# First strip in two column halves, second batch tile turned early, replicated loads as single transfers

### Which function is being tuned?

```python
e = stack([tbl_f[ids[:, f]] for f in range(32)], axis=1)      # [512, 32 fields, 32 dims]
x0, prev, outs = e, e, []
for W in (filter_0, filter_1):           # [1, 32*32, 128] and [1, 32*128, 128]
    z = einsum('bhd,bmd->bhmd', x0, prev)
    z = z.reshape(b, h * m, d)
    prev = relu(einsum('bpd,pn->bnd', z, W[0]))
    outs.append(prev)
pooled = sum(concatenate(outs, axis=1), axis=-1)              # [512, 256]
h = concatenate([pooled, dense_ctx], axis=1)
h = maximum(h @ W_top1 + b_top1, 0)
h = maximum(h @ W_top2 + b_top2, 0)
y = h @ W_top3
```

### What does the change do?

Strip 0 is still loaded whole, but its products, its layer 0, its rounding and its low remainders are made in two halves of 256 columns, each with PSUM banks of its own for the replicas and for the sums, so the first quads for ScalarE need half 0 alone. Tile 1 is turned right behind layer 0 of strip 0, into another PSUM bank, and copied to the space of `h1` instead of `xt`; its store is issued behind the loads of strip 1, as before, but without the loads of the tower's weights between them, which now come behind the loads of strip 6. The four replicas of `x_four` come in one transfer rather than four, and the three of the far shift in one rather than three. All sixteen copies of tile 1's factors move from ScalarE to VectorE. ScalarE's copy of the replicas of strip 2 moves from slot 11 of step -1 to slot 1 of step 0. GpSimd issues 26 gathers ahead of its additions rather than 24, and then 0, 3 and 3 rather than 4, 4 and 2 ahead of the first three pairs. New semaphores go with the new steps. The diff, cut to its core:

```diff
@@ -67,22 +67,24 @@
-XS_AHEAD = 7
-EARLY = 24
+XS_BY_VEC = 16
+EARLY = 26
 GATHERS = 2
-CATCH_UP = 2
+FIRST_GATHERS = (0, 3, 3)
+HALF_COLS = COLS // 2
+TOP_STRIP = 6
...
-FIRST_TURN_SLOT = 7
 FOUR_SLOT = 11
+SECOND_FOUR = (0, 1)
 FIRST_FOUR_SLOT = 8
...
@@ -228,8 +238,8 @@
-        FOUR_DMAS = SHIFTS // ST
-        SHIFT_DMAS = SHIFTS // ST + FAR_ROWS // FIELDS
+        FOUR_DMAS = 1
+        SHIFT_DMAS = SHIFTS // ST + 1
...
-        turn_steps = {tile.strip - 3: t for t, tile in enumerate(tiles) if t > 0}
+        turn_steps = {tile.strip - 3: t for t, tile in enumerate(tiles) if t > 1}
+        store_strips = {tile.strip: t for t, tile in enumerate(tiles) if t > 0}
...
-        def turn_bank(first, last):
-            return act_sums[:, 0] if (first, last) == (0, 1) else ps0[:]
+        def turn_bank(t, first):
+            if t == 1:
+                return vec_sums[:, 1]
+            return act_sums[:, 0] if (t, first) == (0, 0) else ps0[:]
+
+        def turned(t):
+
+            return h1[:, 0, 0:tiles[1].strips * P].rearrange("p (k c) -> p k c", c=P) if t == 1 else xt
+
+        def half_cols(h):
+            return slice(h * HALF_COLS, (h + 1) * HALF_COLS)
+
+        four_banks = [vec_sums[:, 2, 0:HALF_COLS], ps_four[:, 0:HALF_COLS]]
+        sum_banks = [vec_sums[:, 3, 0:HALF_COLS], ps0[:, 0:HALF_COLS]]
+
+        def wait_factors(engine, t):
+
+            if t == 0:
+                engine.wait_ge(xs_ready, copies[0])
+            else:
+                engine.wait_ge(xs_ready, copies[t] - XS_BY_VEC)
+                engine.wait_ge(xs_by_vec, XS_BY_VEC)
...
-                more = GATHERS + (2 if p < CATCH_UP else 0)
+                more = FIRST_GATHERS[p] if p < len(FIRST_GATHERS) else GATHERS
...
-                                 xt[:, first:last, f2 * rows:(f2 + 1) * rows]).then_inc(stored, DMA)
+                                 turned(t)[:, first:last, f2 * rows:(f2 + 1) * rows]).then_inc(stored, DMA)
...
+            def load_top():
+                for m in range(M1):
+                    rows = slice(m * GROUP, m * GROUP + CTX)
+                    sp.dma_start(ctx_sb[rows], dense_t).then_inc(top_in, DMA)
...
                     sp.wait_ge(z_ready, PIECES * (a - 1))
                 at = x_rows[a, 0:1, :]
-                for sq in range(SHIFTS // ST):
-                    rows = slice(sq * FIELDS, (sq + 1) * FIELDS)
-                    sp.dma_start(x_four[rows, s], bass.AP(at.tensor, at.offset, [[COLS, FIELDS], [1, COLS]]),
-                                 ).then_inc(four_in[s], DMA)
+                sp.dma_start(x_four[:, s], bass.AP(at.tensor, at.offset, [[0, SHIFTS // ST], [COLS, FIELDS], [1, COLS]]),
+                             ).then_inc(four_in[s], DMA)
                 load_near(a)
-                for copy in range(FAR_ROWS // FIELDS):
-                    rows = slice(copy * FIELDS, (copy + 1) * FIELDS)
-                    sp.dma_start(x_shift[rows, s, FAR],
-                                 bass.AP(at.tensor, at.offset + SHIFTS * COLS, [[COLS, FIELDS], [1, COLS]]),
-                                 ).then_inc(shift_in[s], DMA)
+                sp.dma_start(x_shift[0:FAR_ROWS, s, FAR],
+                             bass.AP(at.tensor, at.offset + SHIFTS * COLS,
+                                     [[0, FAR_ROWS // FIELDS], [COLS, FIELDS], [1, COLS]]),
+                             ).then_inc(shift_in[s], DMA)
...
@@ -387,23 +427,15 @@
             load_shift(1)
-            for m in range(M1):
-                rows = slice(m * GROUP, m * GROUP + CTX)
-                sp.dma_start(ctx_sb[rows], dense_t).then_inc(top_in, DMA)
...
             for a in range(2, STRIPS):
 
-                turn = turn_steps.get(a - 3)
-                if turn is not None:
-                    sp.wait_ge(x_copied, turn + 2)
-                    store_x(turn, 0, tiles[turn].strips, x_stored, parts(tiles[turn]))
+                t = store_strips.get(a)
+                if t is not None:
+                    sp.wait_ge(x_copied, t + 2)
+                    store_x(t, 0, tiles[t].strips, x_stored, parts(tiles[t]))
                 load_shift(a)
+                if a == TOP_STRIP:
+                    load_top()
...
-                if t > 0:
+                if t > 1:
 
                     act.wait_ge(first_stored, FIRST_STORES * DMA)
                     act.wait_ge(x_stored, stores[t - 1] * DMA)
-                nc.scalar.copy(xt[:, first:last], turn_bank(first, last)[:, first * P:last * P].rearrange("p (k c) -> p k c", c=P)
+                nc.scalar.copy(turned(t)[:, first:last], turn_bank(t, first)[:, first * P:last * P].rearrange("p (k c) -> p k c", c=P)
                                ).then_inc(x_copied, 1)
...
-                    act.wait_ge(xs_ready, copies[home[c]])
+                    wait_factors(act, home[c])
...
-                    if a == 0 and XS_AHEAD <= slot < copies[1] - copies[0]:
-                        take_xs(1, slot)
                     if slot in XS_SLOTS and factors is not None and factors > 1:
                         take_xs(factors, XS_SLOTS.index(slot))
-                    if slot == (TURN_SLOT if a >= 0 else FIRST_TURN_SLOT) and turn is not None:
+                    if slot == TURN_SLOT and turn is not None:
                         copy_x(turn, 0, tiles[turn].strips)
                     if slot == (FAR_HIGH_SLOT if a >= 0 else FIRST_FAR_HIGH_SLOT) and a + 2 < STRIPS:
                         far_high(a + 2)
                     if a == -1 and slot == FIRST_FOUR_SLOT:
                         copy_four(1)
-                    if slot == FOUR_SLOT and a + 3 < STRIPS:
-                        copy_four(a + 3)
+                    if (a, slot) == SECOND_FOUR or slot == FOUR_SLOT and 3 <= a + 3 < STRIPS:
+                        copy_four(max(2, a + 3) if slot == FOUR_SLOT else 2)
                     if a == STRIPS - 1 and slot == EARLY_TURN_SLOT:
...
             act.wait_ge(first_stored, FIRST_STORES * DMA)
-            for sq in range(SHIFTS // ST):
-                rows = slice(sq * FIELDS, (sq + 1) * FIELDS)
-                act.dma_start(x_four[rows, 0], bass.AP(at.tensor, at.offset, [[COLS, FIELDS], [1, COLS]]),
-                              ).then_inc(four_in[0], DMA)
-            for copy in range(FAR_ROWS // FIELDS):
-                rows = slice(copy * FIELDS, (copy + 1) * FIELDS)
-                act.dma_start(x_shift[rows, 0, FAR],
-                              bass.AP(at.tensor, at.offset + SHIFTS * COLS, [[COLS, FIELDS], [1, COLS]]),
-                              ).then_inc(shift_in[0], DMA)
+            act.dma_start(x_four[:, 0], bass.AP(at.tensor, at.offset, [[0, SHIFTS // ST], [COLS, FIELDS], [1, COLS]]),
+                          ).then_inc(four_in[0], DMA)
+            act.dma_start(x_shift[0:FAR_ROWS, 0, FAR],
+                          bass.AP(at.tensor, at.offset + SHIFTS * COLS,
+                                  [[0, FAR_ROWS // FIELDS], [COLS, FIELDS], [1, COLS]])).then_inc(shift_in[0], DMA)
             for part_of in range(XS_EARLY, copies[0]):
                 take_xs(0, part_of)
-            copy_four(0)
-            for part_of in range(XS_AHEAD):
-                take_xs(1, part_of)
-            far_high(0)
-            take_cur0(0)
+            act.wait_ge(four_in[0], FOUR_DMAS * DMA)
+            nc.scalar.copy(four_banks[0], x_four[:, 0, half_cols(0)]).then_inc(first_four_ready, 1)
+            nc.scalar.copy(four_banks[1], x_four[:, 0, half_cols(1)]).then_inc(four_ready, 1)
+            act.wait_ge(first_z_ready, 2)
+            nc.scalar.copy(far[:, half_cols(0)], far_whole[:, half_cols(0)]).then_inc(first_far_hi_ready, 1)
+            act.wait_ge(z_ready, 2)
+            nc.scalar.copy(far[:, half_cols(1)], far_whole[:, half_cols(1)]).then_inc(far_hi_ready, 1)
+            act.wait_ge(first_l0_done, 1)
+            nc.scalar.activation(cur0_hi[:, 0, half_cols(0)], sum_banks[0], ACT.Relu).then_inc(first_hi_ready, 1)
+            act.wait_ge(l0_done, 1)
+            nc.scalar.activation(cur0_hi[:, 0, half_cols(1)], sum_banks[1], ACT.Relu).then_inc(cur0_hi_ready, 1)
+            copy_x(1, 0, tiles[1].strips)
             for a in range(-1, STRIPS):
                 step(a)
...
-                    dve.wait_ge(xs_ready, copies[home[a]])
+                    wait_factors(dve, home[a])
...
-            for piece in range(PIECES):
-                product(0, piece)
-            far_low(0)
-            take_cur0(0)
-            add(acc0, acc0_done, 0, ps0[:])
+            def half_products(h, four_copied, made):
+                cols = half_cols(h)
+                dve.wait_ge(shift_in[0], SHIFT_DMAS * DMA)
+                dve.wait_ge(four_copied, 1)
+                for piece in range(PIECES):
+                    if piece == 1:
+                        nc.vector.tensor_tensor(z[0:FAR_ROWS, FAR, cols], x_shift[0:FAR_ROWS, 0, FAR, cols],
+                                                four_banks[h][0:FAR_ROWS], ALU.mult).then_inc(made, 1)
```

(68 more changed lines are left out.)

### Where does the old version spend its time?

The page is one execution under the profiler, slowest core; times in us unless marked ns, Lnnn a source line. Parts: engine busy times, 40 slices in busy tenths (PEclk is TensorE's granted clock), DMA queues, the critical chain, the costliest instruction groups (busy, mean ns, idle before and its releaser), DMA issues.

```text
span 891.2 us, 13402 instructions
## 1 busy us (share of the span) xinstructions
PE 857.3 (96%) x3484; PEld 649.3 (73%) x3484; DVE 752.4 (84%) x2299; ACT 664.4 (75%) x2229; POOL 723.4 (81%) x452
## 2 busy tenths in 40 slices
PE   0779999999999999999999999999999999999998
PEld 0357777777777777777777777777777777777874
DVE  2248999988989999888998989888999889899883
ACT  3568787777877788777877778777888778777752
POOL 6669989888888888888889888888898767777770
PEclk9989999999999999999999999999999999999999
DMA  5870631106330442306330153305412063200000
GB/s 148 185 171 3 149 79 42 33 20 140 71 72 3 91 98 43 71 4 157 70 72 4 42 118 71 72 4 131 89 38 43 12 142 69 69 1 0 1 1 0
DMA packets 43249, 58.59 MB, mean 66 GB/s; under 512 B 23748, under 2 KB 31396, under 8 KB 39077
## 3 DMA queue, kind: packets, MB, share of 16 engines
q1 hardware_dynamic: 38453, 55.15, 26.5%
q0 software_dynamic: 4096, 2.11, 1.9%
q10 hardware_dynamic: 624, 0.49, 0.3%
HBM read 54.56 MB, written 3.15 MB: 65 GB/s over the span
## 4 chain that ended last, share of the span: by engine, by line
PE 93%; SPq 2%; DMA 2%; POOL 1%; issue 1%; ACT 0%; DVE 0%; ACTq 0%
PE vec_sums L727 13%; PE vec_sums L728 13%; PE vec_sums L729 13%; PE act_sums L727 13%; PE act_sums L729 13%; PE act_sums L728 13%; PE ps L717 12%; DMA x_rows<-xt 1%; PE ps L721 1%; POOL emb L286 1%; PE vec_sums L832 1%; SPq L331 1%; DMA emb<-table,ids_sb 0%; PE ps L710 0%; SPq L339 0%
## 5 line engine op out<-in xcount | busy, mean ns | idle before, releaser
L455 ACT ACTIVATE scaled<-act_sums,xs 128x128 f32<-128x128 f32 x2048 | 584.9, 369 | 170.3 <-PE act_sums L729 169.1
L642 DVE SCALAR_TENSOR_TENSOR cur<-vec_sums,xs,cur 128x128 f32<-128x128 f32 x1920 | 522.7, 341 | 37.0 <-PE vec_sums L729 35.4
L298 POOL TENSOR_TENSOR scaled<-scaled 128x1024 f32<-128x1024 f32 x192 | 461.3, 2403 | 96.3 <-ACT scaled L455 91.0
L727 PE MATMUL vec_sums<-w_lo,cur_hi 128*128 128x512 f32 x512 | 251.4, 491 | 0.3 <-DVE cur L642 0.3
L727 PE MATMUL act_sums<-w_lo,cur_hi 128*128 128x512 f32 x512 | 202.4, 395 | 7.5 <-ACT scaled L455 5.9
L729 PE MATMUL act_sums<-w_hi,cur_lo 128*128 128x512 f32 x512 | 200.3, 391 | 0.0
L728 PE MATMUL vec_sums<-w_hi,cur_hi 128*128 128x512 f32 x512 | 200.3, 391 | 0.0
L729 PE MATMUL vec_sums<-w_hi,cur_lo 128*128 128x512 f32 x512 | 200.3, 391 | 0.0
L728 PE MATMUL act_sums<-w_hi,cur_hi 128*128 128x512 f32 x512 | 200.0, 391 | 0.0
L286 POOL DMA_INDIRECT emb<-table,ids_sb x128 | 124.6, 973 | 34.2 <-issue 25.7
L717 PE MATMUL ps<-z,w 128*128 128x512 f32 x256 | 131.3, 596 | 2.6 <-DVE z L574 2.6
(11 more groups left out here) (69 smaller groups left out, 321.2 us busy)
## 6 DMA issues: line engine op xcount, KB each, us to landing
x_shift<-x_rows SPq DMA_DIRECT2D x128, 256.0 KB
x_four<-x_rows SPq DMA_DIRECT2D x124, 64.0 KB, 2.0
x_shift<-x_rows SPq DMA_DIRECT2D x93, 64.0 KB
x_rows<-xt SPq DMA_DIRECT2D x21, 128.0 KB
emb<-table,ids_sb POOLq DMA_INDIRECT x128, 2.5
scaled<-w SPq DMA_DIRECT2D x4, 512.0 KB, 6.2
wt<-W_top SPq DMA_DIRECT2D x2, 512.0 KB, 4.8
w0a<-w_wide SPq DMA_DIRECT2D x4, 64.0 KB
```

Of the source, the lines that this page charges most:

```text
L298: nc.gpsimd.tensor_tensor(total, total, halves[:, n], ALU.add).then_inc(part_added, 1)
L455: last = nc.scalar.activation(scaled[:, p % 2, q, e % 2, i * MAPS:(i + 1) * MAPS], act_sums[:, j % ACT_BANKS, i * MAPS:(i + 1) * MAPS], AC ...
L642: nc.vector.scalar_tensor_tensor(out=cur1[:, c % 2, e, :], in0=vec_sums[:, unit % VEC_BANKS, i * MAPS:(i + 1) * MAPS], scalar=factor(c, QU ...
L727: nc.tensor.matmul(bank, hi, w1_lo[:, maps], start=True, stop=False)
```

### How fast was the old version?

| what | value |
|---|---|
| median of the runs | 892.77 us |
| the profiled execution, its own time | 893.02 us |
| its span in the profile | 891.2 us |
| TensorE matmul busy | 857.3 us (96%) |
| VectorE busy | 752.4 us (84%) |
| GpSimd busy | 723.4 us (81%) |
| ScalarE busy | 664.4 us (75%) |
| DMA, mean over the span | 66 GB/s |
| TensorE's share of the chain that ended last | 93% |
| TensorE busy from 80 to 850 us | 770 of 770 us |

### Did it help?

The kernel needs nearly the same time, 0.37% more.

The changed kernel took 895.74 us (median of 8 runs, 894.84 to 897.47) against 892.75 us before: a ratio of 1.0037, 95% interval 1.0026 to 1.0048. It is slower, by 3 us. The profiled execution took 897.47 us, 1.7 us over the median, with a span of 895.7 us (before: 891.2).

What follows compares the result with a forecast made beforehand. TensorE is busy without a gap from 60 us, so only the start of VectorE's first quad can move. Gains of 4.7 + 1.9 + 1.3 + 0.3 = 8.2 us give 884.6 us, 8 chances in 10 between 882.3 and 887.4 us.

Steps and rivals of the forecast that it cites:

- strip 0 landing at 31.24 us: At the start: strip 0 lands at 31.24 us and the first quad starts at 37.97 us, 6.7 us later.
- the loads of the tower's weights no longer compete with strip 2: Ahead of step 0: given, with step 0 wanting strip 2 only some ten quads later, as why a late strip 2 is unlikely.
- The wait on ScalarE, 4.7 us, would go: Ahead of VectorE's first quad: moving strip 2's replica copy into step 0 and turning tile 1 earlier removes TensorE's 4.7 us wait.
- the strongest way to the other side: Step 0: strips 1 and 2's products come late, the wait moves there with slow clock, costing 9 us: 894.0 us; chance slower 0.02.
- its two conditions: Step 0: VectorE's sixteen copies, or strip 2 landing late, hold back the products of strips 1 and 2.
- The clock, 1.9 us, would come back: From 53.64 to 58.46 us: 4.8 us on TensorE at 0.63 of full speed would be about 3 us, saving 1.9 us.
- The start, 1.3 us: From strip 0's landing to the first quad: halves overlap VectorE, TensorE and ScalarE, an estimated gain of only 1.3 us.
- The sum: Whole kernel: 4.7 + 1.9 + 1.3 + 0.3 = 8.2 us gained, so 884.6 us.
- 0.3: On ScalarE: it loses the turn's copy among its scalings, a gain of 0.3 us.
- All work behind that quad keeps its length: Behind VectorE's first quad, at 58.46 us: all work should keep its length and move with that quad.

### Why was the prediction wrong?

The prediction was 884.6 us, clearly faster; the kernel took 895.74 us, 3 us slower than before.

- **Main cause.** The change loads the four replicas of a strip, and the three copies of its far shift, in one transfer each, with the copies as the outermost dimension. Such a transfer completes with 4 or 3 events where a transfer of one copy completes with 16; to judge by that, it runs on 4 or 3 DMA engines instead of 16. It lands late. With only these loads put back, the changed kernel took 883.34 us instead of 895.74; with only them changed, the kernel before took 908.29 us instead of 892.23. So the merging costs the change 12.4 us and hides all that its other parts bring. It is not that the transfer is one, or large: with the four replicas in two transfers of two copies, which complete with 2 events each, the kernel took 899.16 us, against 890.66 us with one transfer of four copies.
- **The step that failed.** The prediction took the landings as they were: it started its sum at strip 0 landing at 31.24 us and spoke of the single transfers nowhere. Strip 0 landed at 34.71 us, against 30.51 us with the loads put back. The price of the merging, 12.4 us, is the term that the sum lacked. The prediction also said that the loads of the tower's weights no longer compete with strip 2; no run moved them alone, so what that is worth stays open, and strip 2 landed late without them.
- **The wait on ScalarE, 4.7 us, would go.** Right. ScalarE's wait for strip 2's replicas, in step -1 of the engines' fixed program, held TensorE back for 4.7 us in the kernel before. It is gone, and the small waits of 1.3 us that are left stood there before. But the strongest way to the other side that the prediction named is also what happened: strip 2 came late, at 66.64 us, and the wait moved into step 0, where it took 3.4 us and some 3.0 us of clock. The prediction put this at 894.0 us (its own terms, 884.6 + 9, give 893.6) and called it unlikely. That this is near the measured 895.74 us is luck in part: it took 8.2 us as won at the start and 9 us as lost in step 0, and the traces show 1.5 us won and 6.1 us lost. What came true of its two conditions is strip 2 landing late, and not VectorE's sixteen factor copies: with these and the old loads the kernel takes 883.34 us. The copies took 3.75 us there and VectorE then waited another 0.17 us for strip 1, so they were hidden, with little to spare.
- **The clock, 1.9 us, would come back.** The term was read from too wide a window: 0.63 is the mean from 54 to 60 us (and 4.8 us at 0.63 would make 1.8 us), but from 53.64 to 58.46 us the clock was 0.51, which is 2.4 us. That it would come back was wrong in the changed kernel: TensorE stood still for 5.7 us ahead of layer 0 and for 3.4 us in step 0, and the granted clock was 0.65 from 38 to 43 us and 0.72 from 70 to 80 us. It was right with the old loads: 1.00 throughout.
- **The start, 1.3 us.** Undersized for what the halves do, when the loads are left alone: from the landing of strip 0 to the first quad it took 6.7 us before and 5.0 us with the halves and the old loads, 1.7 us. The landing also came 0.7 us earlier, at 30.51 us. In the changed kernel the same stretch took 7.6 us, at the low clock.
- **The sum.** Layer 1 runs in groups of three matmuls (quads), and the forecast was how much earlier the first quad starts whose sums go to VectorE. With the old loads it starts at 48.73 us instead of 58.46, 9.7 us earlier, where 8.2 us were forecast; the three parts are 0.7 us (landing), 1.7 us (halves) and 7.3 us (from the first quad on), the last forecast as 4.7 + 1.9 + 0.3 = 6.9 us. The three are read from one trace each; no run tried the halves or the early turn of tile 1 alone. By the medians the gain with the old loads is 892.23 - 883.34 = 8.9 us.
- **All work behind that quad keeps its length.** Right with the old loads (832.6 us against 832.7), wrong in the changed kernel (838.8 us), where step 0 had the wait of 3.4 us and the low clock behind it.

### What carries over to other kernels?

When several transfers are folded into one, read what becomes the outermost dimension: with c copies outermost (4, 3 or 2), the load completed here with c events, as on c engines, and saving five issues of some 0.45 us per strip made the first landing alone 4.2 us later (34.71 against 30.51 us). Where a change is a bundle of parts, price each line of the diff, the harmless looking tidying too, before the sum is made. And where a forecast leans on data being there, ask of every edit to a load whether the landing row still holds.

### What was not expected of the hardware?

- Completion events show how widely a transfer is spread: 16 for a transfer of 32 rows of 2 KB, 4, 3 and 2 for transfers whose outermost dimension is 4, 3 and 2 copies. The packet counts follow them exactly: 3,255 fewer, which is 31 strips times 112 - 7 completions. Ahead of the 4, 3 or 2 comes one early event that says nothing of the data: for strip 0's replicas, issued at 20.92 us, it came at 22.1 us, and the other four from 31.0 to 31.6 us. No run here had one transfer of several copies with the rows outermost, so whether that would land as early as the separate ones stays open.
- A narrow transfer is slow itself, and slows the wide ones beside it. Strip 2's replicas took 3.2 us from first issue to last completion in four transfers of 16 events, and 8.2 us in one of 4. With only the replicas merged, the far shift, in transfers of 16 events, was there at 32.9 us instead of 30.5. Two transfers of two copies, each of half the bytes, brought strip 0's replicas 2.6 us later than one transfer of four and made the kernel 8.5 us slower.
- The granted clock did not follow the wait ahead of layer 0 by its length alone, in one execution of each kernel. In the kernel before, TensorE stood still for 2.6 us there and the clock stayed at 1.00 from 31.2 to 38 us (first line). In the changed kernel with only the four replicas loaded by separate transfers again, it stood still for 1.9 us and got 0.75 in the same window (second line). With all loads as they were, after 1.7 us, the clock was 1.00.

```profile
31.20:38.00 6.80, 3.98 (x10) 1.61 (x10) 4.50 (x6) 2.96 (x9) 5.22 (x6) 1.00 0.69 164
...
31.20:38.00 6.80, 5.37 (x18) 4.48 (x19) 4.50 (x9) 1.20 (x3) 5.28 (x6) 0.75 0.62 148
```
